# Two chunks' running sums turned as one 128-row tile, counts in two bytes, index copies issued earlier

### Which function is being tuned?

```python
def mp_block(bi, x, src, dst, ew, emask, n_nodes):          # 12 times
    for l in range(N_MP):
        msg = jnp.where(emask[:, None], ew[:, None] * x[src], 0.0)
        agg = jax.ops.segment_sum(msg, dst, num_segments=n_nodes)
        h = jnp.concatenate([x, agg], axis=-1)
        h = jax.nn.relu(h @ W1[bi, l] + b1[bi, l])
        x = x + h @ W2[bi, l] + b2[bi, l]
    return (x, ew)
def pool(di, x, src, dst, ew, emask, k):
    score = jax.nn.relu(x @ w / jnp.linalg.norm(w))
    topv, perm = jax.lax.top_k(score, k)
    xk = x[perm] * topv[:, None]
    ...
# blocks 2 to 4 aggregate in the same way: segment_sum(h[src], dst, num_segments=n)
```

### Which lines change?

1. `sums_dve` puts even slots in partitions 0 to 63 and odd slots in 64 to 127 of one of two tiles. An even slot after the first needs the running total of the odd slot before it, so VectorE copies 64 values down (CARRY) and waits for the copy. TensorE turns only at odd slots and at slot 6: a pair in four transposes of 128 rows, slot 6 alone in four of 64. ScalarE then copies both chunks, in one instruction where nothing is scaled, in eight where rows are scaled, and issues both stores.
2. The counts of the bit search, and the ones that add them up, are 16-bit floats.
3. In four later stages and the last scatter, GpSimd copies a chunk's indices before the last transfer of the chunk ahead of it, across loop bodies too.

```diff
-            v.wait_ge(a_turned, j + 1)
-            nc.vector.tensor_tensor_scan(SA[0:C, SLOT[u], :], factors(p, u)[0][0:C, :], data, SA[0:C, SLOT[u - 1], COLS - 1:COLS],
+            half, tile = (0, u // 2 % 2) if u % 2 == 0 else (1, u // 2 % 2)
+            if u % 2 == 0:
+                v.wait_ge(a_turned, group(p, kk, u) + 1)
+            if u in (2, 4, 6):
+                nc.vector.tensor_copy(CARRY[0:C, :], SA[C:P, 1 - tile, COLS - 1:COLS]).then_inc(carried_on, 1)
+                v.wait_ge(carried_on, (p["S"] * BODIES + kk) * 3 + u // 2)
+                initial = CARRY[0:C, :]
+            else:
+                initial = SA[0:C, tile if half else 1, COLS - 1:COLS]
+            nc.vector.tensor_tensor_scan(SA[half * C:(half + 1) * C, tile, :], factors(p, u)[0][0:C, :], data, initial,
...
         def sums_pe(pe, p, kk, u):
-            j = p["S"] * ECH + kk * UN + u
-            pe.wait_ge(scanned, j + UN + 1)
-            hold(pe, a_copied, j)
+            if u in (0, 2, 4):
+                return
+            g = group(p, kk, u)
+            pe.wait_ge(scanned, p["S"] * ECH + kk * UN + u + UN + 1)
+            hold(pe, a_copied, g)
+            rows = C if u == UN - 1 else P
             for t in range(TPC):
-                ins = nc.tensor.transpose(pA[:, t * C:(t + 1) * C], SA[0:C, SLOT[u], t * P:(t + 1) * P], IDENT[0:C, 0:C])
+                ins = nc.tensor.transpose(pA[:, t * P:t * P + rows], SA[0:rows, u // 2 % 2, t * P:(t + 1) * P], IDENT[0:rows, 0:rows])
             ins.then_inc(a_turned, 1)
...
+            slots = (u,) if u == UN - 1 else (u - 1, u)
...
             if factor is None:
-                nc.scalar.activation(SAT[:, u, :, :].rearrange("p t f -> p (t f)"), pA[:, 0:TPC * C], func).then_inc(a_copied, 1)
+                nc.scalar.activation(SAT[:, slots[0]:u + 1, :, :], turned_rows, func).then_inc(a_copied, 1)
             else:
-                for t in range(TPC):
-                    ins = nc.scalar.activation(SAT[:, u, t, :], pA[:, t * C:(t + 1) * C], func,
-                                               scale=factor[:, bass.ds((kk * UN + u) * TPC + t, 1)])
+                for h, w in enumerate(slots):
+                    for t in range(TPC):
+                        ins = nc.scalar.activation(SAT[:, w, t, :], turned_rows[:, h, t, :], func,
+                                                   scale=factor[:, bass.ds((kk * UN + w) * TPC + t, 1)])
                 ins.then_inc(a_copied, 1)
-            act.wait_ge(a_copied, j + 1)
-            for to in (table if isinstance(table, tuple) else (table,)):
-                act.dma_start(to[cols(kk, u), :].rearrange("(t p) f -> p t f", p=P), SAT[:, u, :, :]).then_inc(tab_out[u], 16)
+            act.wait_ge(a_copied, g + 1)
+            for w in slots:
+                for to in (table if isinstance(table, tuple) else (table,)):
+                    act.dma_start(to[cols(kk, w), :].rearrange("(t p) f -> p t f", p=P), SAT[:, w, :, :]).then_inc(tab_out[w], 16)
...
-            edge_bodies(pool, lambda kk, u: gather(pool, G_L1A, 13, kk, u, [(lambda u, t: GA[:, u, t, 0, :], TAB[0], SUMI)]))
+            rows_of_sums(G_L1A, 13, GA, TAB[0])
...
+            def scatter(kk, u, more):
                 hold(pool, idx_staged, 17 * ECH + kk * UN + u + 1)
                 hold(pool, scaled[0], Q_FIN * ECH + kk * UN + u + 1)
                 for t in range(TPC):
+                    if t == TPC - 1 and more:
+                        stage_targets(kk, u + 1)
                     pool.indirect_dma_start(out, bass.IndirectOffsetOnAxis(IST[:, u, 0, t:t + 1], 0), SAT[:, u, t, :], None,
                                             bounds_check=N - 1, oob_is_err=False).then_inc(scattered[u], 16)
...
-                        nc.tensor.matmul(pH[:, 0:1], ONES[:, :], CNT[:, :], start=True, stop=True).then_inc(bis_pe, 1)
+                        nc.tensor.matmul(pH[:, 0:1], ONES16[:, :], CNT[:, :], start=True, stop=True).then_inc(bis_pe, 1)
```

More of the change, by code:

```diff
@@ L41 @@
 UN = 7
+GROUPS = (UN + 1) // 2
 BODIES = ECH // UN
@@ L58 @@
 NBP = DROW + 2 * FROW
+COUNTS_EXACT = 2048
 NC1 = DROW + FROW
 STEPS = 2 * (BLOCKS - 2)
+assert NC1 <= COUNTS_EXACT
 assert ECH % UN == 0 and DCH == 2 * ECH and EROW == 2 * P and LAST % 8 == 0
@@ L178, in build @@
         FLAG = sb("FLAG", [P, 1], I32)
-        CNT = sb("CNT", [P, 1])
+        CARRY = sb("CARRY", [P, 1])
+        CNT = sb("CNT", [P, 1], F16)
+        ONES16 = sb("ONES16", [P, P], F16)
         KTH = sb("KTH", [P, 8])
@@ L203, in build @@
         d_masked = sem("d_masked")
-        kinds_in, kept_in = sem("kinds_in"), sem("kept_in")
+        carried_on = sem("carried_on")
+        kinds_in = sem("kinds_in")
         dh_ready, d_relu, dy_ready, d_res = ([sem(f"{n}{half}") for half in range(2)] for n in ("dh_ready", "d_relu", "dy_ready", "d_res"))
@@ L224, in build @@
             "f_in", "f1_ready", "f1_relu", "f2_ready", "f2_relu", "f_both"))
-        lk_free, zeros_copied = sem("lk_free"), sem("zeros_copied")
+        lk_free, kept_zeros_in = sem("lk_free"), sem("kept_zeros_in")
         scattered = ring_sems("scattered")
@@ L310, in sums_dve_pre, with group @@
                 nc.vector.tensor_tensor(X[:, cols(kk, u)], X[:, cols(kk, u)], factors(p, u)[1], ALU.mult).then_inc(x_masked, 1)
+        def group(p, kk, u):
+            return (p["S"] * BODIES + kk) * GROUPS + u // 2
         def sums_dve(v, p, kk, u, updated=None, G=None, alone=False):
@@ L365, in sums_act @@
                 factor = KEPT2
-            j = S * ECH + kk * UN + u
-            act.wait_ge(tab_out[u], 16 * stored(S, kk))
-            act.wait_ge(a_turned, j + 3)
+            if u in (0, 2, 4):
+                return
+            slots = (u,) if u == UN - 1 else (u - 1, u)
+            g = group(p, kk, u)
+            for w in slots:
+                act.wait_ge(tab_out[w], 16 * stored(S, kk))
+            act.wait_ge(a_turned, g + 3)
+            turned_rows = pA[:, :].rearrange("p (t h f) -> p h t f", h=2, f=C)[:, 0:len(slots), :, :]
             if factor is None:
-                nc.scalar.activation(SAT[:, u, :, :].rearrange("p t f -> p (t f)"), pA[:, 0:TPC * C], func).then_inc(a_copied, 1)
+                nc.scalar.activation(SAT[:, slots[0]:u + 1, :, :], turned_rows, func).then_inc(a_copied, 1)
             else:
-                for t in range(TPC):
-                    ins = nc.scalar.activation(SAT[:, u, t, :], pA[:, t * C:(t + 1) * C], func,
-                                               scale=factor[:, bass.ds((kk * UN + u) * TPC + t, 1)])
+                for h, w in enumerate(slots):
+                    for t in range(TPC):
+                        ins = nc.scalar.activation(SAT[:, w, t, :], turned_rows[:, h, t, :], func,
+                                                   scale=factor[:, bass.ds((kk * UN + w) * TPC + t, 1)])
                 ins.then_inc(a_copied, 1)
-            act.wait_ge(a_copied, j + 1)
-            for to in (table if isinstance(table, tuple) else (table,)):
-                act.dma_start(to[cols(kk, u), :].rearrange("(t p) f -> p t f", p=P), SAT[:, u, :, :]).then_inc(tab_out[u], 16)
+            act.wait_ge(a_copied, g + 1)
+            for w in slots:
+                for to in (table if isinstance(table, tuple) else (table,)):
+                    act.dma_start(to[cols(kk, w), :].rearrange("(t p) f -> p t f", p=P), SAT[:, w, :, :]).then_inc(tab_out[w], 16)
         def table_done(eng, S):
@@ L1050, in top_k @@
                     sp.wait_ge(sp_in, 16 * (before + 6))
-                    sp.dma_start(KROWS, ROWS[M2_ROW, 1].rearrange("(r h) -> r h", h=EROW)).then_inc(kept_in, 16)
+                    sp.dma_start(KROWS, ROWS[M2_ROW, 1].rearrange("(r h) -> r h", h=EROW)).then_inc(kept_zeros_in, 16)
                     sp.wait_ge(to_sp, 8)
@@ L1107, in _ @@
             table_done(sp, S_ATTR)
-            sp.dma_start(TABW[1][EP:EP + ZEROS, :], TABW[0][EP:EP + ZEROS, :]).then_inc(zeros_copied, 16)
+            sp.dma_start(TABW[1][EP:EP + ZEROS, :], TABW[0][EP:EP + ZEROS, :]).then_inc(kept_zeros_in, 16)
             table_done(sp, S_L1B)
@@ L1117, in _ @@
             hold(sp, x_saved, 16 * 2 * ECH)
-            sp.wait_ge(zeros_copied, 16)
+            sp.wait_ge(kept_zeros_in, 32)
             barrier(sp, 10)
@@ L1176, in _, with rows_of_sums @@
             unet(pool, lambda S: None, lambda b, m: table_done(pool, 2 * b + m), lambda b: stage_indices(pool, 2 * b + 1, 0, 0, [(None, None, SUMI)]), body, lambda n: None, 4)
+            def rows_of_sums(G, n_staged, ring, table):
+                specs = [(lambda u, t: ring[:, u, t, 0, :], table, SUMI)]
+                stage_indices(pool, G, 0, 0, specs)
+                with pool.Fori(0, BODIES - 1) as kk:
+                    for u in range(UN):
+                        gather(pool, G, n_staged, kk, u, specs, False, True)
+                for u in range(UN):
+                    gather(pool, G, n_staged, BODIES - 1, u, specs, False, False)
             barrier(pool, 8)
```

(38 more changed lines are left out.)

### Where does the old version spend its time?

The page is one execution under the profiler, slowest core; times in us unless marked ns, Lnnn a source line. Parts: engine busy times, 40 slices in busy tenths (PEclk is TensorE's granted clock), DMA queues, the critical chain, the costliest instruction groups (busy, mean ns, idle before and its releaser), DMA issues.

```text
span 8589.0 us, 123517 instructions
## 1 busy us (share of the span) xinstructions
PE 6643.9 (77%) x23020; PEld 3277.3 (38%) x23020; DVE 4494.5 (52%) x7133; ACT 3050.0 (36%) x6766; POOL 4490.6 (52%) x5110
## 2 busy tenths in 40 slices
PE   5677757743999715999999998998699767767963
PEld 1122223322433213444444444444444443345652
DVE  6723343146543366667667567644666642066652
ACT  0033322311434302444444444433334444346741
POOL 0177738731644203655667767764170667713556
PEclk9899979975999857999999999999799879977985
DMA  0144443215654206445456556433345544344531
GB/s 23 32 133 135 137 109 81 61 27 157 175 154 121 84 10 164 113 125 145 117 129 159 118 128 157 116 92 77 95 108 128 134 126 119 103 132 156 180 112 39
DMA packets 1473253, 968.33 MB, mean 113 GB/s; under 512 B 1043056, under 2 KB 1173856, under 8 KB 1472784
## 3 DMA queue, kind: packets, MB, share of 16 engines
q1 hardware_dynamic: 770216, 554.32, 23.2%
q10 hardware_dynamic: 577370, 277.38, 11.2%
q0 software_dynamic: 125440, 134.09, 8.5%
HBM read 673.95 MB, written 292.73 MB: 113 GB/s over the span
## 4 chain that ended last, share of the span: by engine, by line
PE 51%; issue 16%; POOL 14%; DVE 10%; DMA 2%; SPq 2%; ACT 2%; DVEq 1%; POOLq 1%; ACTq 1%
POOL SCR L403 11%; PE pDH L588 6%; PE pDY L599 6%; PE pY L445 5%; PE pH L436 5%; PE pH L437 4%; PE pGA L418 3%; PE pSC L588 2%; PE pA L353 2%; PE pSE L599 2%; PE pDY L500 2%; PE pSE L500 1%; PE pDH L492 1%; PE pSE L643 1%; DVE SA L333 1%
## 5 line engine op out<-in xcount | busy, mean ns | idle before, releaser
L403 POOL DMA_INDIRECT SCR<-sums,IST x2744 | 2864.2, 1044 | 1470.0 <-issue 1320.4
L390 POOL COPY IST<-SUMI 128x4 int32 (+1 forms) x784 | 204.6, 261 | 1346.2 <-SPq L235 534.2
L457 ACT ACTIVATE sH<-pH,WED 128x512 f32<-128x512 f32 x588 | 404.2, 687 | 1348.9 <-PE pY L445 1329.7
L607 DVE SCALAR_TENSOR_TENSOR SCR<-pDY,SCR 128x512 f32<-128x512 f32 x560 | 418.4, 747 | 816.7 <-PE pDY L599 809.8
L353 PE MATMUL pA<-IDENT,SA 64*128 64x64 f32 x3528 | 447.8, 256 | 454.9 <-DVE SA L333 259.6
L462 DVE SCALAR_TENSOR_TENSOR X<-pY,WED,X 128x512 f32 (+1 forms) x588 | 440.1, 748 | 678.5 <-PE pY L445 672.6
L418 PE MATMUL pGA<-IDENT,SCR 128*128 128x128 f32 x2940 | 484.4, 291 | 333.6 <-DMA SCR<-sums,IST 245.5
L594 ACT ACTIVATE sDH<-pDH,SCR 128x512 f32<-128x512 f32 x560 | 384.9, 687 | 891.9 <-PE pDH L588 748.1
L588 PE MATMUL pDH<-SCR 128*128 128x512 f32 x1120 | 626.6, 642 | 74.9 <-DVE SCR L607 24.2
L436 PE MATMUL pH<-X,WED 128*128 (+1 forms) x1176 | 633.9, 621 | 29.4 <-ACT sGA L451 28.1
L418 PEld LDWEIGHTS pGA<-IDENT,SCR 128*128 128x128 f32 x2940 | 378.8, 150 | 727.3 <-issue 726.4
(11 more groups left out here) (275 smaller groups left out, 11548.6 us busy)
## 6 DMA issues: line engine op xcount, KB each, us to landing
SCR<-edge_factors SPq DMA_DIRECT2D x980, 128.0 KB
SCR<-dense_and_x_cols SPq DMA_DIRECT2D x394, 256.0 KB, 2.8
dense_and_x_cols<-SCR ACTq DMA_DIRECT2D x392, 256.0 KB, 2.4
sums<-SAT ACTq DMA_DIRECT2D x735, 128.0 KB
SCR<-sums SPq DMA_DIRECT2D x735, 128.0 KB
SCR<-dense_factors SPq DMA_DIRECT2D x396, 128.0 KB
SCR<-sums,IST POOLq DMA_INDIRECT x2744
SK<-keep_row SPq DMA_DIRECT2D x539, 64.0 KB
```

The costliest lines, as they stand in the source:

```text
L403: pool.indirect_dma_start(dest(u, t), None, table, bass.IndirectOffsetOnAxis(IST[:, u, n, t:t + 1], 0)).then_inc(rows_in[u], 16)
L457: nc.scalar.activation(sH[:, :], pH[:, :], ACT.Relu, bias=BE[:, 0:1]).then_inc(eh_relu, 1)
L607: nc.vector.scalar_tensor_tensor(out=COUT[:, h, :] if last else CX[:, h, :], in0=PDY[h][:, :], scalar=CW[:, s, 2 * P + 1:2 * P + 2], in1=C ...
```

### What were the times without the change?

| what | value |
|---|---|
| time, median of 3 (range) | 8588.78 us (8578.69 to 8589.15) |
| profiled execution, its span | 8590.93 us, 8589.0 us |
| mean granted TensorE clock | 0.887 of full |
| TensorE matmuls busy | 6643.9 us, 77% of the span |
| TensorE weight loads busy (overlap the matmuls) | 3277.3 us, 38% |
| VectorE busy | 4494.5 us, 52% |
| ScalarE busy | 3050.0 us, 36% |
| GpSimd busy | 4490.6 us, 52% |
| chain that ended last, by engine | TensorE 51%, issue 16%, GpSimd 14%, VectorE 10% |

### Did it help?

Change in run time: +0.32%.

The changed kernel takes 8611.05 us (7 runs, 8609.66 to 8620.67), the kernel before 8586.05 us in the 7 runs beside and before it (8578.69 to 8589.15). The ratio is 1.0032, 95% interval 1.002 to 1.0043: slower by about 25 us, where 166 us less was forecast.

A forecast was written before the change was run, and what follows sets the result against it. TensorE was taken to bound the layers in which most sums are fused. Savings of 100 + 36 + 32 + 15, less 15 for carries, made 168 us; the forecast was 8420 us, range 8340 to 8500.

The forecast's parts named there:

- That TensorE bounds these layers: Layers where most sums are fused: TensorE busy 2453 of 2604 us; fewer transposes save 2.4 us per body, 167 us.
- That eight copies in a row take back 0.4 us: Scaled copies out of pA on ScalarE: eight in a row delay the chain's relu, costing 8 us per scaled stage, about 65.
- That the strongest way to be slower was this stall: Every fused stage: bunched work at odd slots stalls TensorE 1 us or more three times per body, near 8620 us; slower 0.03.
- Two-byte counts, 36 us: Bit search, 129 steps: one matmul pass instead of two, at 0.58 us, saves some 0.28 us each, 36 us in all.
- The last scatter, 32 us: Last scatter, GpSimd the limit: each chunk's first transfer no longer waits 1.03 us for its index copy, saving 32 us.
- the gather stages, 15 us: Three gather stages near GpSimd's limit: a saving of 0.7 us per body, 15 us in all.
- The carries, 15 us: Three to five stages where the scan is the limit: carry copies cost about 0.2 us three times per body, 15 us.
- the small parts: Bit search, last scatter and gather stages: savings of 36, 32 and 15 us.
- the term of +100 us for the first part: Fused-sum layers: 167 us saved by fewer transposes, less about 65 us for the relu held back, leaves about 100 us.

### Why was the prediction wrong?

The main cause: with the change ScalarE copies two chunks' sums out of pA and issues both stores in one block, 1.75 + 0.94 us instead of 0.93 + 0.38 us. The block stands ahead of a relu on which the next matmul of the node chain waits, so TensorE idles about 1.27 us twice per body in a layer with scaled sums and one chain: 17.8 us in a layer that became 17.2 us longer. The five layers of this kind lost 82.8 us and the two with two chains 10.9, 93.7 us in all. Bunching alone, put on the kernel before without pairs, carries or wide turns, cost 93.0 us in the same layers (74.9 and 18.1); spreading two of the three pairs out again halved the waits from 14 to 7 in a layer with one chain and gave back 54.6 us.

Step by step:

- **That TensorE bounds these layers, so that fewer turns shorten them by 167 us in ten stages.** This step failed, in two ways. Its size was taken from the mean record of one turn, 236 and 273 ns, times the number of turns. Turns overlap: four narrow ones, of 0.46 us in the record, were followed by the next matmul 0.39 us after they began (5009.01 to 5009.40), four wide ones after 0.44 us (5025.58 to 5026.02). The row of the narrow turns showed it already: 188 of them were busy 21.7 us, not 188 x 236 ns = 44 us. A body saves 7 x 0.39 - (3 x 0.44 + 0.39) = 1.0 us, not 2.4; in the layer looked at, TensorE's busy time fell from 289.75 to 282.40 us. The Trainium skill ("Trainium Kernel Development and Optimization", section "Performance Expectations") calls matmul busy time a bad metric for how close a kernel is to roofline, because matmuls are pipelined. This trace agrees on the overlap, with 4 x 236 ns recorded and 0.39 us taken. And being busy 94% of a stretch did not make TensorE the only limit. Where a turn fell away, the next matmul of the node chain waited for VectorE's step of that chain instead: such waits grew from 2.5 to 9.8 us in the layer, about as much as TensorE's work shrank. They stayed at 9.8 us, and the layer at 306.7 us against 307.0, when each pair was copied by one unscaled instruction and TensorE worked 9.8 us less than before. With bunching alone, on the old turns, they were 2.4 us. The path through ScalarE had no room either: the relu ended 0.08 us before the matmul that needs it began. So in the five layers with one chain none of the turns' saving is seen in the time. Elsewhere a part of it may be: in three stages outside the seven layers bunching alone cost 52.8 us and the whole first part only 19.3.
- **That eight copies in a row take back 0.4 us at three slots of a body, 65 us in all.** The mechanism was right; the size was not. Slack had been put at half a microsecond, from waits of the relu on the copies; at the slot looked at the timeline has 0.08 us. The second store's issue was left out of the sum: one takes 0.38 us on ScalarE's queue, two take 0.94. The block grew by (1.75 + 0.94) - (0.93 + 0.38) = 1.38 us; less the slack that is 1.30, and 1.33 was seen at one slot. Of three slots, two have such a matmul close behind.
- **That the strongest way to be slower was this stall, at 1 us or more three times per body, ending near 8620 us.** The stall is what happened, two times per body rather than three, and not as strongly in every stage; the chance of 0.03 was far too small. That the time, 8611 us, lies so near to the figure is partly luck, as the stall and the gains elsewhere both came out in other sizes.
- **Two-byte counts, 36 us.** Right in kind, but too small: 0.28 us per step had been forecast, and 0.43 came. A step went from 2.67 us (matmuls at 2974.70 and 2977.37) to 2.24 us, over 129 steps 55 us; the two stretches with the searches together are 47.9 us shorter, and 52 us where the counts and index copies were tried alone.
- **The last scatter, 32 us, and the gather stages, 15 us.** The last stage became 42.0 us shorter, 0.86 us per chunk. The three gather stages gave 12.7 us where these parts were tried alone (2.9, 4.9 and 4.9).
- **The carries, 15 us.** The first sum, where VectorE's scans are 81% of the path, went from its first load to its last store in 81.3 instead of 78.4 us (1184.11 to 1265.37, before 1186.07 to 1264.42), which is 2.9 us for 21 carries, 0.14 us each; 0.2 had been put on one, from no row of the trace. With the whole first part in place, the stages outside the seven layers take 33 us longer than without it: 19.3 in the three stages named above, and 4.8 and 7.7 in the two that begin at 5952.84 and 7557.94 us in the kernel before, where VectorE is busy 165 of 225 and 198 of 258 us. Bunching alone made those two 0.3 and 5.2 us longer, so some 7 us there, for 42 carries, are not explained by bunching. That they are the carries is likely and was not tried by itself.

The sum of the small parts was foreseen in kind and a fifth too small (83 us forecast, 104 measured with the counts and index copies alone). What turned a gain into a loss is the term of +100 us for the first part, less 15 for its carries, which is really -125 us.

### What carries over to other kernels?

Before work is merged into larger, rarer pieces, look in the timeline at what stands behind each piece on every engine's fixed order: work of the same total length costs time if it moves ahead of something that was just in time. Work taken off the busiest engine saves nothing where its next instruction then waits for another engine. Read the slack from two end times, of the producer and of the consumer's own earlier work, not from busy shares. And take the cost of pipelined instructions from one group's start to the next one's start, not from the mean length of a record.

### What did the runs show of the hardware that was not expected?

- Turns by TensorE: each is recorded with 273 ns (128 rows) or 236 ns (64 rows), but four in a row hold the engine 0.44 and 0.39 us, in a layer with a granted clock of 0.97. Halving the rows saves next to nothing: 0.05 us of four. The Trainium skill ("TensorE: Matmul & The Clock Gate", section "Part 4: PE-mode transpose") has about 275 ns for one of 128 x 128 in two-byte floats within a kernel, and puts most of it down to access latency. The record here, of 273 ns in four-byte floats, agrees, and the 0.44 us for four fit a latency that overlaps.
- A store issued from ScalarE's queue holds that engine for 0.38 us, two in a row for 0.94 to 1.02 us, though the data land only about 2 us after. The Trainium skill ("Perfetto Trace Analysis", section "What "DMA-bound" means") says that such a window on the issuing engine is the making of descriptors and not the transfer. Here it counts like any other work of ScalarE: it is a third of the block that delays the relu.
- Cutting a copy out of pA into 64-column pieces makes it about three times as dear: eight of 128 x 64, with a factor per row, take 1.75 us, while one of 128 x 512, the same elements without a factor, took 0.60 us (at 4908.92 us, with one copy per pair).
